# Graph network on one core: block numbers without range checks, one comparison for the low-digit one-hots, one signal per pair in the rank loop

### What does this kernel compute?

```python
h = relu(layernorm(x))
q, k, v = h @ Wq + bq, h @ Wk + bk, h @ Wv + bv          # 8 heads of 8
logits = sum(q[dst] * k[src]) / sqrt(8) + edge_attr       # per edge and head
attn = segment_softmax(logits, dst)
x = x + segment_sum(v[src] * attn, dst) @ Wo + bo

h = relu(layernorm(x))
e = h @ W_P + b + W_pos                                    # 128 wide
for l in range(2):                                         # 4 heads of 32
    att = exp(clip(sum((e[src] @ qT[l]) * (e[dst] @ kT[l])), -10, 10))
    agg = segment_sum(att / (segment_sum(att, src)[src] + 1e-8) * (e[dst] @ vT[l]), src)
    e = layer_norm(agg + e) * scale[l] + bias[l]
out = x + e @ inv_w + inv_b
```

### What does the change do?

The run-time range checks of the block numbers and offsets that TensorE loads are left out (passes a, b and c; those of the vector engine's loads stay). The low digit is kept as f16, and the four one-hots of a group come from one `tensor_tensor` with broadcast operands where there were four `tensor_scalar`. In the rank loop the vector engine signals once per pair instead of twice per column, ACT once per pair of diagonals, and the scratch outputs get a second buffer per pair.

```diff
         def onehots(g, b):
             ...
-            for j in range(EG):
-                done = nc.vector.tensor_scalar(B16[:, b, j, :], iota16[:, :], klo[:, g * EG + j:g * EG + j + 1],
-                                               None, ALU.is_equal)
-            done.then_inc(s_oh, 1)
+            nc.vector.tensor_tensor(B16[:, b, :, :], iota_l, klo[:, cols].unsqueeze(2).to_broadcast([P, EG, P]),
+                                    ALU.is_equal).then_inc(s_oh, 1)
 ...
         # rank loop, vector engine
-                    since(dve, s_first, g * EG)
+                    since(dve, s_first, g * (EG // 2))
                     onehots(g + 1, 1 - b)
 ...
-                    since(dve, s_first, c - 1)
-                    dve.wait_ge(s_bc, u + 1)
+                    if k == 0:
+                        since(dve, s_first, u - 1)
+                        dve.wait_ge(s_bc, u + 1)
                     nc.vector.scalar_tensor_tensor(
-                        scr[:, k, 0:(k + 1) * P], ...,
-                        accum_out=rank[:, s, j:j + 1]).then_inc(s_rank, 1)
-                    dve.wait_ge(s_look, u + 1)
+                        scr[:, u % 2, k, 0:(k + 1) * P], ...,
+                        accum_out=rank[:, s, j:j + 1])
+                    if k == 0:
+                        dve.wait_ge(s_look, u + 1)
-                    nc.vector.scalar_tensor_tensor(
-                        scr2[:, k, :], ...,
-                        accum_out=first[:, s, j:j + 1]).then_inc(s_first, 1)
+                    done = nc.vector.scalar_tensor_tensor(
+                        scr2[:, u % 2, k, :], ...,
+                        accum_out=first[:, s, j:j + 1])
+                    if k == 1:
+                        done.then_inc(s_first, 1)
 ...
         # rank loop, TensorE
-                    pe.wait_ge(s_diag, 2 * u + 2)
-                    since(pe, s_rank, 2 * u - 2)
+                    pe.wait_ge(s_diag, u + 1)
+                    since(pe, s_first, u - 1)
                     nc.tensor.matmul(KEYS[n], ...).then_inc(s_bc, 1)
-                    since(pe, s_first, 2 * u - 2)
 ...
         # rank loop, ACT
-            def diagonal(c):
-                nc.scalar.activation(diag[:, c % (2 * EG), :], ident16[:, :], ACT.Copy,
-                                     scale=keyc[:, c:c + 1]).then_inc(s_diag, 1)
+            def diagonals(u):
+                for c in (2 * u, 2 * u + 1):
+                    done = nc.scalar.activation(diag[:, c % (2 * EG), :], ident16[:, :], ACT.Copy,
+                                                scale=keyc[:, c:c + 1])
+                done.then_inc(s_diag, 1)
 ...
         def load_tensor(table, g, most):                    # passes a and b
             _, got = nc.values_load_multi_w_load_instructions(
-                table[:, g * TG:(g + 1) * TG], min_val=0, max_val=most, engines=[mybir.EngineType.PE])
+                table[:, g * TG:(g + 1) * TG], min_val=0, max_val=most, engines=[mybir.EngineType.PE],
+                skip_runtime_bounds_check_because=CLAMPED)
 ...
             def load(g):                                    # pass c
                 _, blocks[g % 3] = nc.values_load_multi_w_load_instructions(
-                    blk1[:, g * TG:(g + 1) * TG], min_val=0, max_val=NB - 1,
-                    engines=[mybir.EngineType.PE])
+                    blk1[:, g * TG:(g + 1) * TG], min_val=0, max_val=NB - 1, engines=[mybir.EngineType.PE],
+                    skip_runtime_bounds_check_because=CLAMPED)
```

More of the change, by code:

```diff
@@ L32 @@
 FAR = -1000
+CLAMPED = "the vector engine clamps the block numbers to the last block"
 EARLY, BESIDE, BETWEEN = 104, 0, 8
@@ L119, in build @@
         digit_i = take(EC, dt=i32)
-        khi = take(EC, dt=f16)
-        klo, keyc = take(EC), take(EC)
+        khi, klo = take(EC, dt=f16), take(EC, dt=f16)
+        keyc = take(EC)
         A16 = take(2, EG, HI, dt=f16)
@@ L128, in build @@
         Hs = take(2, P)[0:HI]
-        scr, scr2 = take(2, 2 * P), take(2, P)
+        scr, scr2 = take(2, 2, 2 * P), take(2, 2, P)
         rank, first = take(QUAD, EG), take(QUAD, EG)
@@ L239, in build @@
         s_bc = sem("s_bc")
-        s_rank = sem("s_rank")
         s_look = sem("s_look")
@@ L379, in build @@
         iota_h = iota16[:, 0:HI].unsqueeze(1).to_broadcast([P, EG, HI])
+        iota_l = iota16[:, :].unsqueeze(1).to_broadcast([P, EG, P])
         def onehots(g, b):
@@ L434, in sort_vector @@
                     u, k = c // 2, c % 2
-                    since(dve, s_first, c - 1)
-                    dve.wait_ge(s_bc, u + 1)
+                    if k == 0:
+                        since(dve, s_first, u - 1)
+                        dve.wait_ge(s_bc, u + 1)
                     nc.vector.scalar_tensor_tensor(
-                        scr[:, k, 0:(k + 1) * P], KEYS[u % 2][:, 0:(k + 1) * P], keyc[:, c:c + 1],
+                        scr[:, u % 2, k, 0:(k + 1) * P], KEYS[u % 2][:, 0:(k + 1) * P], keyc[:, c:c + 1],
                         ones_below[:, (1 - k) * P:2 * P], ALU.is_equal, ALU.mult,
-                        accum_out=rank[:, s, j:j + 1]).then_inc(s_rank, 1)
-                    dve.wait_ge(s_look, u + 1)
-                    nc.vector.scalar_tensor_tensor(
-                        scr2[:, k, :], LOOK[u % 2][:, k * P:(k + 1) * P], 1.0, B16[:, b, j, :], ALU.mult, ALU.mult,
-                        accum_out=first[:, s, j:j + 1]).then_inc(s_first, 1)
+                        accum_out=rank[:, s, j:j + 1])
+                    if k == 0:
+                        dve.wait_ge(s_look, u + 1)
+                    done = nc.vector.scalar_tensor_tensor(
+                        scr2[:, u % 2, k, :], LOOK[u % 2][:, k * P:(k + 1) * P], 1.0, B16[:, b, j, :], ALU.mult, ALU.mult,
+                        accum_out=first[:, s, j:j + 1])
+                    if k == 1:
+                        done.then_inc(s_first, 1)
                     if 0 <= c - QUAD * EG < 3 * (2 * NB + 1):
@@ L452, in rows_vector @@
             more = MORE[q % 2]
-            dve.wait_ge(s_first, (q + 1) * QUAD * EG)
+            dve.wait_ge(s_first, (q + 1) * QUAD * EG // 2)
             dve.wait_ge(s_more, q + 1)
@@ L566, in table @@
                 nc.scalar.copy(Hs[:, slot, :], H).then_inc(s_hs, 1)
-            for c in range(EG):
-                diagonal(c)
+            for u in range(EG // 2):
+                diagonals(u)
             table(1, 0)
@@ L579, in sort_scalar @@
                         since(act, s_bc, u - 1)
-                        diagonal(2 * u + EG)
-                        diagonal(2 * u + EG + 1)
+                        diagonals(u + EG // 2)
                 if g + 1 < NEG:
```

### What did one profiled run look like?

One profiled execution on the slowest core, in us unless ns is written; L12 is line 12 of the kernel. 1 busy time (PEld: TensorE's weight loads), 2 busy tenths in 40 slices (PEclk: granted clock), 3 DMA queues, 4 the chain that ended last, 5 costly groups with the idle time before them and its releaser, 6 DMA issues.

```text
span 4136.2 us, 42134 instructions
## 1 busy us (share of the span) xinstructions
PE 2045.8 (49%) x10220; PEld 1762.9 (43%) x10220; DVE 1644.0 (40%) x5782; ACT 892.7 (22%) x2543; POOL 2113.4 (51%) x2168
## 2 busy tenths in 40 slices
PE   1164444555433333320013985566666646666666
PEld 0043333333323333320002873566666636666665
DVE  5285555445412222212131553333333533333336
ACT  0013333333210000000000112233333323333332
POOL 4514444444456666667774003565665346555561
PEclk9999999999955555555555556666666766666666
DMA  2000000000022222220000003333333333333332
GB/s 62 1 1 3 3 3 3 3 3 3 3 82 71 67 69 66 71 34 1 1 1 1 1 1 98 92 100 101 101 101 96 63 103 101 99 100 98 98 100 32
DMA packets 127587, 211.06 MB, mean 51 GB/s; under 512 B 59466, under 2 KB 70412, under 8 KB 126988
## 3 DMA queue, kind: packets, MB, share of 16 engines
q0 software_dynamic: 82944, 146.87, 13.0%
q1 hardware_dynamic: 44428, 61.51, 5.1%
HBM read 193.75 MB, written 14.47 MB: 50 GB/s over the span
## 4 chain that ended last, share of the span: by engine, by line
another core or an unknown queue 38%; PE 23%; DVE 19%; issue 15%; ACT 4%; DVEq 1%; DMA 1%; POOL 0%; ACTq 0%; SPq 0%; POOLq 0%
PE PS L1249 5%; PE PS L1026 5%; PE PS L881 4%; DVE arena L386 2%; DVE work L1177 2%; DVE red L1182 2%; PE PS L1259 2%; PE PS L534 2%; ACT arena L556 1%; DVE work L1169 1%; DVE work L1194 1%; PE PS L489 1%; PE PS L507 1%; PE PS L1261 1%
## 5 line engine op out<-in xcount | busy, mean ns | idle before, releaser
L589 POOL DMA_INDIRECT sorted_d<-S,rows x416 | 401.7, 966 | 571.9 <-DVE rows L466 445.0
L1157 POOL DMA_INDIRECT arena<-kv_d,S x528 | 521.0, 987 | 338.0 <-DVE work L1194 189.3
L1157 POOL DMA_INDIRECT kv<-kv_d,S x352 | 348.4, 990 | 619.4 <-DMA S<-grouped_d 307.8
L1249 PE MATMUL PS<-arena,work 128*128 x1760 | 387.8, 388 | 384.0 <-DVE work L1177 313.0
L1259 PE MATMUL PS<-work,R 128*128 128x128 f32 x1760 | 536.0, 398 | 56.1 <-issue 44.8
L801 POOL DMA_INDIRECT kv<-kv_d,S x440 | 416.6, 947 | 243.4 <-issue 126.1
L1249 PEld LDWEIGHTS PS<-arena,work 128*128 128x128 f32 x1760 | 334.8, 283 | 429.0 <-issue 428.5
L598 POOL DMA_INDIRECT grouped_d<-pay,rows x416 | 418.8, 1007 | 170.1 <-issue 131.9
L881 PE MATMUL PS<-R,work 128*128 x880 | 238.6, 430 | 436.8 <-issue 357.6
L1216 ACT ACTIVATE R<-iota,gate 128x128 f32<-128x128 f32 x880 | 279.8, 388 | 704.8 <-remote 574.0
L1261 PEld LDWEIGHTS PS<-wts,R 128*128 128x128 f32 x1760 | 383.5, 265 | 90.7 <-issue 90.2
(11 more groups left out here) (253 smaller groups left out, 2951.4 us busy)
## 6 DMA issues: line engine op xcount, KB each, us to landing
work<-segT_d SPq DMA_DIRECT2D x165, 256.0 KB
kv<-kv_d,S POOLq DMA_INDIRECT x792
arena<-kv_d,S POOLq DMA_INDIRECT x528
grouped_d<-pay,rows POOLq DMA_INDIRECT x416
sorted_d<-S,rows POOLq DMA_INDIRECT x416
kv_d<-arena SPq DMA_DIRECT2D x12, 512.0 KB, 2.9
sorted_d<-S SPq DMA_DIRECT2D x1, 2200.0 KB, 8.0
S<-sorted_d SPq DMA_DIRECT2D x1, 2200.0 KB, 8.8
```

The lines of the kernel that those rows point to most:

```text
L589: gp.indirect_dma_start(out=sorted_d, out_offset=bass.IndirectOffsetOnAxis(ap=rows0[0:n, c:c + 1], axis=0), in_=S0[0:n, c, :], in_offset=N ...
L1157: gp.indirect_dma_start(out=ring[s][:, j, :], out_offset=None, in_=kv1_d[l], in_offset=bass.IndirectOffsetOnAxis(ap=S1[:, t, 1:2], axis=0) ...
L1249: done = nc.tensor.matmul(banks[7][:, j * DM:(j + 1) * DM], RT[:, g % 2, j * P:(j + 1) * P], table[:, ds(blocks[g % 3][j] * (3 * DM), DM)] ...
```

### How long did it take before?

| | |
|---|---|
| time, median of 3 (lowest to highest) | 4117.25 us (4107.26 to 4137.44) |
| profiled execution: own time / span | 4138.07 / 4136.2 us |
| busy, share of the span | PE 49%, PEld 43%, DVE 40%, ACT 22%, POOL 51% |
| chain that ended last, by engine | unknown queue 38%, PE 23%, DVE 19%, issue 15%, ACT 4% |
| granted TensorE clock, mean | 0.702 |

### What was expected?

It took TensorE's instruction issue in the passes over the tiles as the main bound, with GpSimd's gathers next. 90 + 55 + 110 + 10 = 265 us, discounted for gathers taking over as the limit: 3870 us, range 3720 to 4030.

### Faster or slower?

New time over old: 0.954, so faster.

| | before | after |
|---|---|---|
| time, median of 10 | 4131.65 us | 3939.63 us |
| ratio after / before | | 0.954 (95%: 0.952 to 0.956) |
| profiled execution's span | 4136.2 us | 3941.4 us |
| instructions in the trace | 42134 | 37782 |

The account below looks back on a forecast made before the run.

Parts of the forecast that it names:

- The one-hots change little ... With the signals I give the count and the rank loop ... 10 us: Count and rank loop: one long comparison costs about what four short ones do; with fewer signals, 10 us gained.
- Checks, pass b, 90 us: Pass b, where TensorE sets the pace: checks taken as 0.8 us of each group's 2.1 us issue, 110 groups, 90 us.
- Checks, pass a, 55 us: Pass a: TensorE has 357.6 us of issue, but GpSimd's gathers come next; at most 117 us can go, half taken, 55.
- Checks, pass c, 110 us: Pass c, two layers: gathers wait 189.3 us for slots, behind late TensorE instructions; fewer instructions return about 110 us.
- The other side: Whole kernel 4140 us: checks cost TensorE nothing, gathers' landing bounds passes a and c, one long comparison delays transposes 0.3 us.
- The signals of the rank loop: Rank loop: its chain runs through ACT and TensorE copies that stay; signals, count and rank loop together get 10 us.

### Why was the prediction right in size and wrong in reason?

The time (3940 us, forecast 3870 with 3720 to 4030) lay in the range by luck: of the 265 us of the sum 255 were to come from the range checks, which alone gave 58, and 10 from the comparison and the signals together, of which the comparison alone gave 127.

**Main cause of the outcome: the single comparison ended a 120 us stall in the count of the sort.** The kernel before with that edit alone was 127 us faster (4005 against 4132 us), of the 192 of the whole change, and its count went from 213 to 85.5 us. The stall was not vector work. While GpSimd sent scatters without a break, one every 1.26 us, TensorE's signals reached the vector engine 20 us after its matmuls are recorded as ended; with two groups under way that is 10 us a group, and a group that needs 1 us took 11.2. The single comparison of 512 elements reads two SBUF operands for 0.69 us and holds GpSimd back while it does: a scatter took 1.30 us instead of 0.96, one came every 1.61 us, and the stall was gone. That it takes scatters in close succession is shown with the vector engine's code left as it was: with 52 scatters spaced 1.70 us apart by a wait for every second group, the count took 90.6 us. Whether the distance counts or the step with the groups isn't separated, and what delays the signal inside the chip stays open.

The Trainium skill, SBUF — State Buffer, section Who interferes with whom, says that a vector instruction with two SBUF inputs and a GpSimd instruction that reads SBUF exclude each other, and that the one that is second blocks fully. The traces agree where the vector engine has two SBUF inputs (0.96 us became 1.30). The section also reports a probe in which tensor_tensor did not stall a DMA; here tensor_tensor did hold up GpSimd's indirect DMA, and the measurement decides. The traces also go further than its "for the whole instruction": beside an unbroken row of 128-element tensor_tensor one scatter was held for 102.76 us, across some 500 of them. The same section says that TensorE and ACT never wait on anyone. That is about ports; here their work did wait, on signals.

**The step that failed: "The one-hots change little ... With the signals I give the count and the rank loop ... 10 us".** The forecast priced the four comparisons by their busy time, 0.74 us a group, from rows of 700 to 1600 us, where the count is already over. In the count the same group took 2.05 us on average, 213 us for 104 groups, and the page's first slices (TensorE 1 of 10 busy, the vector engine 2 of 10 in the second) showed that neither was working. The term was 10 us; the one comparison alone measured 127 us. The busy time of an instruction didn't show what it did to the scatters beside it.

**Checks, pass b, 90 us: the mechanism was right, the size was off.** TensorE does set the pace there, but the checks cost 0.47 us a group of four values and not the 0.8 taken; with them alone left out, pass b was 52 us shorter, and 39 us shorter in the whole change. Only about 100 of its 110 groups gain: the first nine run beside the last scatters and take 132 to 145 us together, checks or not. There the reading went wrong: the forecast spread TensorE's 229.8 us of "issue" over 110 groups, 2.1 us each, but nearly all of it lies ahead of and in those first groups. In the kernel before, from 2112 to 2232 us, and from there to 2472 us:

```profile
L1026 PE MATMUL PS<-work,R 128*128 128x72 f32 x62 | 19.5, 438 | 204.4 <-issue 202.8 <-DVE work L1007 1.5
L1026 PE MATMUL PS<-work,R 128*128 128x72 f32 x818 | 203.1, 429 | 35.7 <-issue 27.1 <-ACT work L1016 4.2 <-DVE work L1007 1.1
```

The 102 groups of the second line have 0.27 us of it each.

**Checks, pass a, 55 us: wrong.** Alone they gave 6.5 us there, and the stretch behind it grew by 8. After the change TensorE's "issue" time of 358 us has become 332 us of waiting for the vector engine, which itself waits 384 us there for a release that the profile can't name, as in the count; that it is the same stall wasn't tested in pass a. The gathers stand as close there as the scatters do in the count (0.95 us busy, 0.30 between), and the prediction took GpSimd's idle time as free to go.

**Checks, pass c, 110 us: wrong.** Alone they gave 13 us of 1478. I read matmuls 0.34 us apart as instructions coming late, which fewer instructions would cure; only three matmuls of that timeline came so. TensorE's wait for the vector engine there grew from 313 to 397 us after the change, and GpSimd's wait for free slots was 189.3 us before and 190.9 after. In both traces the vector engine and ACT wait there for 7 to 10 us at a time while gathers go out every 1.25 us, and this looks like the stall of the count; it wasn't tested in pass c.

**The other side** (the checks hide behind queued matmuls, and the gathers bound a and c) was nearly true of passes a and c; it didn't come out because of pass b, which gained, and of the count, where the one long comparison that it took for a cost gave 127 us.

**The signals of the rank loop**: the ratios of the one comparison alone (0.969) and of the checks alone (0.985) multiply to 0.9545, the measured 0.954, so the times show nothing for fewer signals, to within some 25 us. The traces hint at the 10 us: the rank loop took 849.2 us with the one comparison alone and 838.9 after the whole change, and 837.6 with the whole change and one short comparison a group added to the count. These are single traces, and where only the checks were left out the unchanged rank loop differed by 3 us (853.2 and 849.8). In the rank loop itself the one comparison does help: with it alone, 16 columns took about 30 us late in the loop against 33 before, and that paid for the 48 scatters that the shorter count had left over. Why it helps there wasn't isolated; after the whole change the rank loop's scatters are slower too (1018 against 957 ns), and ACT's waits for a release that the profile can't name, up to 11.7 us before, still reach 8.9 us.

### What carries over to other kernels?

When an engine sits idle behind a signal whose sender finished long ago, look at what GpSimd is doing: here indirect DMAs issued back to back held TensorE's signals up by 20 us, and spacing them out by a wait that paces itself on the pipeline took the stall away. But count the work that is moved: scatters pushed out of one stage stall the next (122 us gained, 118 given back, when all were moved). A stage that hands off rarely would be the place for them; no run tried one. Price a change stage by stage: the same instruction that is worth nothing in a long average was worth 127 us in the one stage where it stood beside a burst of scatters.

### What did the runs show of the hardware?

- TensorE's signals come late beside unbroken indirect DMAs of GpSimd: 20 us, or 10 us a group, at 1.26 us apart, and not at all at 1.61, 1.70 or 1.93 us apart with one scatter to two groups. Where between 1.26 and 1.61 it begins wasn't tried. Two engines that wait for the same matmuls are let go at the same instant: in pass b after, beside the last scatters, the matmuls of a group are recorded from 1983.84 to 1985.82 and their followers start 19 us later:

```profile
1983.84 1.98 PE L1030 MATMUL PS<-work,R 128*128 128x72 f32 x8 [9.68 <-issue]
...
2004.91 0.22 ACT L1020 COPY work<-S 128x32 f32<-128x32 f32 x1 [21.47 <-remote]
2004.91 0.42 DVE L1011 TENSOR_TENSOR work<-arena,S 128x256 f32<-128x256 f32 x1 [20.41 <-remote]
...
2005.53 1.97 PE L1030 MATMUL PS<-work,R 128*128 128x72 f32 x8 [19.71 <-issue]
```

  The signal's own record is late, as in the count. Whether the matmul is late too, and only its record early, these traces can't tell. The profile names the releaser "remote", since it finds none that ended just before. What holds it up inside the chip stays open.
- The delay builds up: in the count before the first ten groups ran at 0.9 us each beside the scatters, and the gaps then grew from 1.0 through 1.9, 3.3, 5.4, 6.1 and 9.6 to 10.3 us, where they stayed until the 104 scatters were out.
- A scatter was held for as long as a row of two-input vector instructions without a gap lasted (102.76 us, some 500 instructions), yet four tensor_scalar and one short tensor_tensor a group leave it at 0.96 us.
- Pass b still has this stall after the change: its first nine groups, beside the last 96 scatters, take up to 22 us each and 145 us in all, where the later ones take 1.7 us each.
